# A graph network with two graphs a core: degrees, biases, edge sizes and high parts change engines

**Trace summary.** The page is one execution under the profiler, slowest core; times in us unless marked ns, Lnnn a source line. Parts: engine busy times, 40 slices in busy tenths (PEclk is TensorE's granted clock), DMA queues, the critical chain, the costliest instruction groups (busy, mean ns, idle before and its releaser), DMA issues.

```text
span 132.9 us, 2772 instructions; the slowest of 8 cores (129.1 to 132.9 us)
## 1 busy us (share of the span) xinstructions
PE 120.6 (91%) x789; PEld 109.4 (82%) x789; DVE 94.3 (71%) x263; ACT 59.1 (45%) x123; POOL 21.7 (16%) x31
## 2 busy tenths in 40 slices
PE   4997999999789989999999999999999999999900
PEld 4775989788489889999988987787899999999900
DVE  1226244715999998858999799688798954749962
ACT  2643021359999654000123695262818406550360
POOL 4000000000000000002122000000015968920440
PEclk9998555999999999959999999999999999999985
DMA  2989999100001975540000000000000000000044
GB/s 65 250 220 255 310 322 265 19 0 2 0 0 40 352 184 218 171 152 0 0 0 0 5 2 0 0 0 5 2 0 0 0 5 2 0 5 0 0 152 166
DMA packets 7282, 10.53 MB, mean 79 GB/s; under 512 B 475, under 2 KB 3940, under 8 KB 7268
## 3 DMA queue, kind: packets, MB, share of 16 engines
q1 hardware_dynamic: 6836, 9.84, 24.8%
q10 hardware_dynamic: 432, 0.52, 1.6%
HBM read 9.31 MB, written 1.05 MB: 78 GB/s over the span
## 4 chain that ended last, share of the span: by engine, by line
PE 66%; DVE 12%; issue 8%; DMA 4%; ACT 3%; SPq 2%; POOL 1%; DVEq 1%; POOLq 1%; ACTq 0%
PE banks L267 61%; DMA bk_in<-L_gnn_bk 4%; PE banks L279 3%; DVE attn L864 2%; DVE big_lo L794 1%; SPq L201 1%; DVE two_lo L794 1%; PE banks L323 1%; ACT attn L623 1%; POOL rstd L1260 1%; DVE stats L949 1%; DVE xw L922 1%; DVE inc_t L875 1%; ACT two_hi L563 1%; DVE mean_var L944 1%
## 5 line engine op out<-in xcount | busy, mean ns | idle before, releaser
L1260 POOL TENSOR_TENSOR rstd<-var,minus_half 128x2 f32<-128x2 f32 x12 | 8.5, 706 | 105.3 <-DVE var L953 105.3
L267 PE MATMUL banks<-two_hi,big_hi 128*128 128x258 f32 x32 | 9.4, 294 | 1.9 <-ACT si_row L563 1.2
L563 ACT ACTIVATE two_hi<-x 128x256 fp32r<-128x256 f32 x8 | 3.3, 420 | 17.0 <-DVE x L959 17.0
L267 PE MATMUL banks<-one_hi,big_hi 128*128 128x256 f32 x32 | 9.8, 306 | 0.0
L267 PE MATMUL banks<-one_lo,big_hi 128*128 128x256 f32 x32 | 9.8, 306 | 0.0
L267 PE MATMUL banks<-one_hi,big_lo 128*128 128x256 f32 x32 | 9.8, 305 | 0.0
L267 PE MATMUL banks<-w_hi,big_hi 128*128 128x256 f32 x32 | 9.4, 295 | 0.0
L267 PE MATMUL banks<-w_hi,big_lo 128*128 128x256 f32 x32 | 9.0, 282 | 0.0
L267 PE MATMUL banks<-two_hi,big_lo 128*128 128x258 f32 x32 | 9.0, 282 | 0.0
L563 ACT ACTIVATE one_hi<-xw 128x256 fp32r<-128x256 f32 x16 | 6.0, 412 | 6.8 <-DVE xw L1008 3.5
L267 PE MATMUL banks<-w_lo,big_hi 128*128 128x256 f32 x32 | 9.0, 282 | 0.0
(11 more groups left out here) (146 smaller groups left out, 391.1 us busy)
## 6 DMA issues: line engine op xcount, KB each, us to landing
adj_in<-adjt SPq DMA_DIRECT2D x4, 512.0 KB, 9.6
adj_in<-adj SPq DMA_DIRECT2D x2, 1024.0 KB, 6.2
x_in<-x SPq DMA_DIRECT2D x2, 512.0 KB, 12.1
out<-xw SPq DMA_DIRECT2D x4, 256.0 KB, 2.2
xw<-L_gnn_Wk SPq DMA_DIRECT2D x4, 128.0 KB, 4.4
attn<-xt SPq DMA_DIRECT2D x2, 256.0 KB, 5.8
attn<-L_gnn_W SPq DMA_DIRECT2D x1, 512.0 KB, 6.5
adj_in<-L_gnn_W SPq DMA_DIRECT2D x1, 512.0 KB, 3.7
```

What stands on the lines that cost most here:

```text
L267: last = nc.tensor.matmul(to, left, right, start=(start and t == 0), stop=(stop and t == len(terms) - 1))
L563: nc.scalar.activation(dst, src, ACT.Copy, scale=scale).then_inc(signal, 1)
L1260: nc.gpsimd.tensor_tensor(rstd[n][g][:, b], var[n][g][:, b], minus_half[:, b], ALU.pow).then_inc(rstd_done[n][g], 1)
```

**Timings so far.**

| | before |
|---|---|
| measured time, median of 2 | 136.44 us (133.91 and 138.97) |
| time of the profiled execution | 134.43 us |
| its span, slowest core (all: 129.1 to 132.9) | 132.9 us |
| TensorE busy | 120.6 us, 91% |
| VectorE busy | 94.3 us, 71% |
| ScalarE busy | 59.1 us, 45% |
| GpSimd busy | 21.7 us, 16% |
| chain that ended last | TensorE 66%, VectorE 12%, issue 8%, DMA 4%, ScalarE 3% |
| DMA | 10.53 MB, mean 79 GB/s |

**Computes.**

```python
# layer 0: attention on a dense adjacency, three hops
Xw = X @ Wv + bv
e = leaky_relu(sj[None, :] + si[:, None] + ab, 0.2)    # si, sj: columns of Xw @ aw
alpha = A * exp(e)
T = alpha / (alpha.sum(-1, keepdims=True) + 1e-12)
H = X @ Wk[0] + bk[0] + (T @ X) @ Wk[1] + bk[1] + (T @ T @ X) @ Wk[2] + bk[2]
x = layernorm(X + relu(H))
# layer 1: hypergraph convolution, twice, with a layer norm between
Hm = (adj != 0)                                       # incidence
Dn = where(Hm @ adj[0] > 0, 1 / (Hm @ adj[0]), 0)     # node degrees, weights = first row of adj
Be = 1 / Hm.sum(0)                                    # edge sizes
conv(v, W, b) = Dn * (Hm @ (Be * (Hm.T @ (v @ W.T)))) + b
h = layer_norm(relu(conv(x, W1, b1)), gamma, beta)
out = layernorm(x + conv(h, W2, b2) + x)
```

**Patch.**

- Degrees: a VectorE pass over adj per block of nodes, (adj != 0) * first row, with the sum as a side result, in place of the matmuls with the weight column. The first row of adj is loaded to all partitions.
- Bias: bk is loaded to all partitions, its three rows are added on GpSimd, and GpSimd adds the row to the middle columns of xw for each graph. The matmuls with the split bk go.
- Edge sizes: ScalarE sums each block of the transposed incidence, in place of the column of ones in the edge products.
- GpSimd makes x1 (the output of the first layer norm) and the high parts of alpha, of the second graph's x and of Wk[2]. ScalarE takes graph 0's four copies of xw from VectorE.
- Epsilon of the layer norms comes in as a third record of the statistics (count 0, mean 0, sum of squares eps*n), which drops a VectorE step.
- Loops: the first hop of graph 1 and the edge products of graph 0 finish one output block after another; those of graph 0's first hop and graph 1's edge products go by input block.
- New orders of the loads and on all engines.

```diff
+            def load_w_row(g):
+                sp.wait_ge(lrelu_steps[g], NB + 1)
+                sp.dma_start(w_row[g][:, :], across(adj[g, 0])).then_inc(w_row_loaded[g], DMA)
...
+            load_wb(0, 0)
+            load_wb(0, 1)
+            load_wvt()
+            load_vec()
+            load_wb(1, 0)
+            load_wb(1, 1)
+            load_wa()
+            load_ab()
             load_next_xt()
-            load_adjt(0)
-            load_adjt(1)
+            load_adjt(0, 0)
+            load_adjt(0, 1)
+            load_adjt(1, 0)
+            load_bk()
             load_x(0)
+            load_adjt(1, 1)
+            load_rows()
+            load_adj(0)
+            load_w_row(0)
             load_x(1)
-            sp.dma_start(b1_row[:, :], across(b1)).then_inc(rows_loaded, DMA)
-            sp.dma_start(b2_row[:, :], across(b2)).then_inc(rows_loaded, DMA)
-            load_adj(0)
-            sp.wait_ge(al_lo_done[0], NB)
-            sp.wait_ge(al_hi_done[0], NB)
-            sp.dma_start(w1_raw, w1t.rearrange("(k p) c -> p k c", p=P)).then_inc(w1_loaded, DMA)
+            load_w_row(1)
             load_adj(1)
-            sp.wait_ge(inc_done[0], NB)
-            sp.dma_start(w2_raw, W2.rearrange("(k p) c -> p k c", p=P)).then_inc(w2_loaded, DMA)
-            sp.dma_start(gamma_raw, across(gamma)).then_inc(w2_loaded, DMA)
-            sp.dma_start(beta_raw, across(beta)).then_inc(w2_loaded, DMA)
+            load_w1()
+            load_w2()
...
-            def hop_one(g):
-                if g == 0:
+            def hop_one_first(j):
+                if j == 0:
                     pe.wait_ge(y2_lo_done[1], NB)
                     pe.wait_ge(score_cols[1], 2)
                     pe.wait_ge(lrelu_steps[1], 1)
+                pe.wait_ge(al_hi_done[0], j + 1)
+                pe.wait_ge(al_lo_done[0], j + 1)
+                for r in range(NB):
+                    a_hi, a_lo = at(al_hi[0], j, r), at(al_lo[0], j, r)
+                    product(bank[0][r][:, 0:DA], [(a_hi, y2_hi[0][:, j, :])], start=(j == 0), stop=False)
+                    product(bank[0][r][:, 0:D], [(a_hi, y2_lo[0][:, j, :])], start=False, stop=False)
+                    last = product(bank[0][r][:, 0:DA], [(a_lo, y2_hi[0][:, j, :])], start=False, stop=(j == NB - 1))
+                    if j == NB - 1:
+                        last.then_inc(hop1_ps[0], 1)
+
+            def hop_one_next(r):
+                if r == 0:
+                    for j in range(NB):
+                        pe.wait_ge(al_hi_done[1], j + 1)
+                        pe.wait_ge(al_lo_done[1], j + 1)
+                pe.wait_ge(xw_done[1], r + 1)
                 for j in range(NB):
-                    pe.wait_ge(al_hi_done[g], j + 1)
-                    pe.wait_ge(al_lo_done[g], j + 1)
-                    for r in range(NB):
-                        if g == 1 and j == 0:
-                            pe.wait_ge(xw_done[1], r + 1)
-                        a_hi, a_lo = at(al_hi[g], j, r), at(al_lo[g], j, r)
-                        product(bank[g][r][:, 0:DA], [(a_hi, y2_hi[g][:, j, :])], start=(j == 0), stop=False)
-                        product(bank[g][r][:, 0:D], [(a_hi, y2_lo[g][:, j, :])], start=False, stop=False)
-                        last = product(bank[g][r][:, 0:DA], [(a_lo, y2_hi[g][:, j, :])],
-                                       start=False, stop=(j == NB - 1))
-                        if j == NB - 1:
-                            last.then_inc(hop1_ps[g], 1)
+                    a_hi, a_lo = at(al_hi[1], j, r), at(al_lo[1], j, r)
+                    product(bank[1][r][:, 0:DA], [(a_hi, y2_hi[1][:, j, :])], start=(j == 0), stop=False)
+                    product(bank[1][r][:, 0:D], [(a_hi, y2_lo[1][:, j, :])], start=False, stop=False)
+                    last = product(bank[1][r][:, 0:DA], [(a_lo, y2_hi[1][:, j, :])], start=False, stop=(j == NB - 1))
+                last.then_inc(hop1_ps[1], 1)
 
             def hop_two(g, *blocks):
-                pe.wait_ge(v_done[g], V_FIRST + NB - 1)
+                pe.wait_ge(v_done[g], NB)
                 for r in blocks:
-                    if g == 1 and r == NB - 1:
-                        pe.wait_ge(dn_steps, 2)
                     for j in range(NB):
                         if r == 0:
                             pe.wait_ge(v_hi_done[g], j + 1)
@@ -401,31 +439,27 @@
                             start=(j == 0), stop=(j == NB - 1))
                     last.then_inc(hop2_ps[g], 1)
 
-            def degrees():
-                pe.wait_ge(v_done[1], V_FIRST + NB - 1)
-                for g in range(G):
-                    pe.wait_ge(inc_t_done[g], NB)
-                    pe.wait_ge(w_steps[g], 2)
-                    for r in range(NB):
-                        last = product(bank_deg[:, r, g, :], [(at(inc_t[g], e, r), w_col[g][:, e, :])
-                                                              for e in range(NB)])
-                last.then_inc(dn_steps, 1)
-
...
+            def edges_by_node(g, c):
+                if c == 0:
+                    pe.wait_ge(sum_done[g], NB)
+                pe.wait_ge(inc_done[g], c + 1)
+                pe.wait_ge(x1_hi_done[g], c + 1)
+                pe.wait_ge(x1_lo_done[g], c + 1)
+                for e in range(NB):
+                    last = product(bank[g][e][:, 0:D], [(at(inc[g], c, e), b[:, c, 0:D]) for b in (x1_hi[g], x1_lo[g])],
+                                   start=(c == 0), stop=(c == NB - 1))
+                    if c == NB - 1:
+                        last.then_inc(m_ps[g], 1)
+
+            def edges_by_edge(g, e):
+                if e == 0:
+                    pe.wait_ge(sum_done[g], NB)
+                    pe.wait_ge(inc_done[g], NB)
+                    pe.wait_ge(x1_hi_done[g], NB)
+                    pe.wait_ge(x1_lo_done[g], NB)
+                last = product(bank[g][e][:, 0:D], [(at(inc[g], c, e), b[:, c, 0:D]) for c in range(NB)
+                                                    for b in (x1_hi[g], x1_lo[g])])
+                last.then_inc(m_ps[g], 1)
 
...
             pe.wait_ge(ident_done, 2)
+            zero_banks()
             keep_warm(8)
-            zero_banks()
-            project_first(0, 0, 1, 2, 3)
-            project_first(1, 0, 1, 2, 3)
+            project_first(0, 1)
+            project_first(0, 0)
+            project_first(0, 2)
+            project_first(1, 0)
+            project_first(1, 1)
+            project_first(0, 3)
             vector_columns()
-            add_hop_biases()
-            project_first(2, 0, 1)
-            score_columns()
-            project_first(2, 2, 3)
-            project_y2(0, 0, 1, 2, 3)
-            project_xw(0, 1)
+            project_first(1, 2)
+            score_weights()
+            project_first(1, 3)
+            score_constant()
+            project_first(2, 0)
+            project_y2(0, 0)
+            project_y2(0, 1)
+            project_y2(0, 2)
+            project_y2(0, 3)
+            project_first(2, 1)
+            project_first(2, 2)
             transpose_si(0)
-            project_y2(1, 0, 1, 2, 3)
-            project_xw(2, 3)
+            project_first(2, 3)
+            project_y2(1, 0)
+            project_y2(1, 1)
+            project_y2(1, 2)
+            project_y2(1, 3)
+            project_xw(0)
+            project_xw(1)
             transpose_si(1)
-            hop_one(0)
-            hop_one(1)
-            hop_two(0, 0, 1)
-            degrees()
-            hop_two(0, 2, 3)
-            hop_two(1, 0, 1, 2, 3)
-            edges_of_x(0)
-            edges_of_x(1)
+            project_xw(2)
+            project_xw(3)
+            hop_one_first(0)
+            hop_one_first(1)
+            hop_one_first(2)
+            hop_one_first(3)
+            hop_one_next(0)
+            hop_one_next(1)
+            hop_one_next(2)
+            hop_one_next(3)
+            hop_two(0, 0)
+            hop_two(0, 1)
+            hop_two(0, 2)
+            hop_two(0, 3)
+            hop_two(1, 0)
+            hop_two(1, 1)
+            hop_two(1, 2)
+            hop_two(1, 3)
+            edges_by_edge(0, 0)
+            edges_by_edge(0, 1)
+            edges_by_edge(0, 2)
+            edges_by_edge(0, 3)
+            edges_by_node(1, 0)
+            edges_by_node(1, 1)
+            edges_by_node(1, 2)
+            edges_by_node(1, 3)
...
+            def edge_sizes(g, *blocks):
+                for e in blocks:
+                    act.wait_ge(inc_t_done[g], e + 1)
+                    act.wait_ge(al_lo_done[g], NB)
+                    if e > 0:
+                        act.wait_ge(be_steps[g], e)
+                    nc.scalar.activation(attn[g][:, 2 - 2 * g, :], f32(inc_t[g][:, e, :]), ACT.Copy,
+                                         accum_out=be_count[g][:, e:e + 1]).then_inc(be_steps[g], 1)
 
...
+            def degree(g, *blocks):
+                dve.wait_ge(w_row_loaded[g], DMA)
+                for c in blocks:
```

(225 more changed lines are left out.)

552 lines of the change are left out of this document (235 added, 317 removed).

**Predicted.** The prediction took the kernel to be bound by TensorE, busy 120.6 of 132.9 us. Sum: 134.4 - 3.7 - 1.0 - 0.9 - 1.2 - 1.0 + 2.5 = 129.1; predicted 129 us, range 125.5 to 133.

**Outcome.** Change in run time: +1.1%.

The changed kernel takes 136.34 us (median of 11 runs) against 135.47 us of the kernel before (10 runs): 1.0108 of it, 95% interval 1.0061 to 1.0155. It is slower by about 1.5 us, where some 5 us less had been expected.

What follows compares the result with a forecast made beforehand.

Steps and rivals of the forecast that it cites:

- Work that leaves TensorE: On TensorE: 32 two-column degree matmuls go, 3.7 us, and eight bias matmuls at the same pace, 1.0 us.
- the bias wait: On TensorE: its wait for the split bias goes, 0.9 us.
- ScalarE's relief: Ahead of the first hop: ScalarE, full, gives eight high parts to GpSimd and takes four xw copies; 1.0 us gained.
- New waits 2.5 us: At the edge products and the start: x1 passes through GpSimd, VectorE has less time; 2.5 us lost.
- The named way to the other side: First hop and edge products: GpSimd's 128x512 passes twice as long, over 6 us of waits, 135 us; slower given 0.05.
- Clock, 1.2 us back: Behind the degree products: at full clock the stretch would be 1.6 us shorter, of which 1.2 us was expected.
- The fall behind the degree products: Granted clock of 0.73 over six us right behind the degree products, expected to go mostly with them.

**Why the prediction was wrong.**

The prediction was 129 us (125.5 to 133) with 0.82 for faster; measured were 136.34 us, 1.011 of before (1.006 to 1.016).

**Main cause.** The change gave GpSimd work over SBUF beside VectorE (the bias addition and the high parts of alpha), and VectorE's passes with two SBUF operands that were started meanwhile stood still. Beside a bias addition of 2.83 us one subtraction took 2.89 us instead of 0.69; the eight low parts of alpha went from 686 to 1231 ns, the eight products with adj from 687 to 883 ns, together 5.9 us of VectorE's time just where it feeds the first hop. TensorE stood idle 5.6 us there. Leaving out GpSimd's bias work (and with it the biases in the output) and putting the high parts of alpha back on ScalarE, with the rest of the change in place, brought the passes to 687 and 686 ns and the kernel to 130.87 us, 0.972 of before (0.964 to 0.980). Leaving out the bias work alone came to about the same, 130.13 us in the median, with more scatter (127.8 to 134.4). So the GpSimd work takes some 4% of the time, more than all that the change lost. Taking away only the high parts' share gave most of it too (131.43 us with the high parts on ScalarE and the bias addition kept, 0.98 of the median before, a ratio that its interval, 0.984 to 1.010, leaves unsettled). TensorE's wait was 2.5 or 2.6 us in all three. What sets this rest was not separated: ScalarE's time, or the new loop, by which graph 1's first hop starts only with all four blocks of alpha. With that loop put back alone the kernel took 139.28 us, as TensorE then waited 6.5 us for a copy of xw that the new order of ScalarE makes late, so that run can't judge the loop.

The Trainium skill, SBUF — State Buffer, section "Who interferes with whom", says that a VectorE instruction with two SBUF inputs contends with a GpSimd instruction that reads SBUF, that the one issued second waits for the whole of the other, and that VectorE with at most one SBUF input outside its two-port modes is not hit. The trace agrees on the two-input passes and on PSUM: the blocked subtraction ended 0.55 us after the GpSimd pass, and subtractions from PSUM stayed at 420 ns (417 before). Passes with one SBUF input are not safe as such: with only the high parts moved in the kernel before, comparisons that read one tensor from SBUF took 0.80 and 0.84 us beside a high part, 0.42 us otherwise. That fits the rule only if these comparisons run in a two-port mode, and no run here shows their mode. By that rule the bias addition and the high parts would have been priced on VectorE too.

**Work that leaves TensorE** (3.7 us of degree products, 1.0 us of bias matmuls): 4.7 us were counted, and in the median of the cores its busy time fell by 4.6 us (118.0 to 113.4). Its parts were less exact. The bias matmuls, priced like the two-column degree products, took 2.2 us on the slowest core before:

```profile
L291 PE MATMUL banks<-bk_split,bk_ones 64*128 64x256 f32 x8 | 2.2, 338 | 0.9 <-DVE bk_split L794 0.9
```

The first hop started 3.65 us earlier, against 1.9 us counted for the bias wait and ScalarE's relief, and a share of the bias matmuls. How this splits over the new orders of loads and steps was not separated.

**ScalarE's relief pays 1.0 us, as GpSimd takes 0.5 us for a high part, and GpSimd's bias addition costs nothing.** This is the step that failed. The price of the moved work was looked for on GpSimd alone, not on VectorE: the passes that feed the first hop took 5.9 us more there. The bias addition, 2.60 us each for two, was not in the sum at all, and it made the longest block. The high part took 0.87 us on GpSimd, as it too waits for VectorE. In the kernel before with nothing changed but the high parts moved, the first hop did start about 1 us earlier on cores of equal clock, and lost it again: the second hop started at 47.05 instead of 46.8 us. The stretch from 36 to 42 us, read as lying ahead of the first hop, lies mostly inside it, as its first product on that core starts at 37.0 us; from 30 to 36 us ScalarE had 5.87 and VectorE 4.45 us of 6.

**New waits 2.5 us.** Mis-sized, 10.2 us came: 5.6 us ahead of graph 1's first hop, 2.8 us ahead of the edge products, 1.8 us on the centred W2, whose load now waits for graph 0's degree passes (it was issued at 70.9 us, before at 53.5 us). The named way to the other side (GpSimd's high parts take twice as long beside a busy VectorE and pace the first hop, over 6 us of waits, 135 us) came close in its time, and names the same two engines; but the larger cost was on VectorE's passes, not on GpSimd's. A change of less than 2% either way had been given a chance of 0.13.

**The second gap and its loop.** The edge products of graph 0 do start only with all of x1, and TensorE waits 2.8 us. But with that loop by input block again the kernel took 136.19 us, 1.016 of before: the gap moved to graph 1's edge products. With either loop TensorE waits there for x1, the end of the layer norm's chain: VectorE is 5.99 of 6 us busy between 54 and 60 us, and GpSimd's passes for x1 take 0.88 us in the mean, 0.55 to 1.43 each. Whether x1's move to GpSimd is the cause was not tried.

**Clock, 1.2 us back.** The fall behind the degree products went, as forecast: the granted clock between 54 and 60 us is 1.00, 0.73 before. But a new one came: behind the idle stretch of 36 to 42 us it is 0.57 for six us, near the lower level (1.2 of 2.4 GHz). Over the whole span the dies' median clock is 0.945 and 0.941, against 0.960 and 0.955. The term was counted as if no new idle stretch would come; with only the bias work left out the same stretch of 36 to 48 us is at 0.86 to 1.00 on all cores, against 0.72 on seven of eight in the changed kernel.

**What to carry to other kernels.**

Work moved to GpSimd is priced twice: by its own passes, and by VectorE's passes beside it that read SBUF, those with two SBUF operands above all, and here also comparisons with one. Count such overlaps before the move, and put GpSimd's long passes where VectorE works from PSUM, or where nobody waits for VectorE. Look for such a block in the trace before the move too: here it already held one, which the next section shows. And what leaves the bottleneck engine is worth nothing where the next stage's operands are made by an engine that is already full: ask for each stage that gets shorter who must now deliver earlier.

**What the runs showed that was not expected.**

- The kernel before shows the block already. Of its nine subtractions of 128x256 with both operands in SBUF on VectorE, the median is 0.42 us; one took 1.19 us. It was started beside a GpSimd pass and ended 0.28 us behind it (start us, us):

```profile
113.59 1.05 POOL L1266 TENSOR_SCALAR x_b<-x 128x1024 f32<-128x1024 f32 x1
...
113.73 1.19 DVE L794 TENSOR_TENSOR one_lo<-xw,one_hi 128x256 fp32r<-128x256 f32 x1 [2.20 <-POOL one_lo L1247]
```

- A blocked VectorE pass stands in the profile as busy, not as waiting: VectorE's share rose from 71% to 74% and its rows show no idle time before the slow groups. Only the mean of a group against the same form in another run, or a single pass of 2.89 us beside others of 0.68, gives it away.
- It works in both directions: GpSimd's high part of 128x512 took 0.62 us where it ran by itself and 1.05 us beside a low part.
- Two tensor operands cost GpSimd much more than one: 2.40 us for an addition of 128x1024 at the end of the kernel, 1.05 us for a multiplication by a constant on the same width. The Trainium skill, GPSIMD Engine Reference, section "Engine selection", puts two-input operations at about twice VectorE's time and one-input ones near its rate. For two inputs the trace agrees roughly: the same subtraction of 128x256 takes 0.74 us on GpSimd and 0.42 us (the median) on VectorE.
